# First layer of a two-layer attention kernel: first image taken by pieces, rounded parts of the next image in groups 3 to 6, output product in two halves, queries turned two groups ahead

**Profile.** The page is one execution under the profiler, slowest core; times in us unless marked ns, Lnnn a source line. Parts: engine busy times, 40 slices in busy tenths (PEclk is TensorE's granted clock), DMA queues, the critical chain, the costliest instruction groups (busy, mean ns, idle before and its releaser), DMA issues. The chain is left out here.

```text
span 2340.9 us, 31988 instructions
## 1 busy us (share of the span) xinstructions
PE 2131.3 (91%) x12680; PEld 1511.7 (65%) x12680; DVE 1383.4 (59%) x2042; ACT 833.8 (36%) x1807; POOL 581.7 (25%) x495
## 2 busy tenths in 40 slices
PE   6999999999699899999999999999999999999810
PEld 6888888889566466666666666666666666665500
DVE  4667766767307838556565683864756558380452
ACT  4434444343244233332342333333334233333142
POOL 2233122321221422222232332222223233212000
PEclk9999999999899899999999999999999999999865
DMA  2201222020376864865686586487568658646578
GB/s 106 81 38 44 82 82 81 1 81 41 126 259 224 286 217 160 289 230 210 226 280 210 182 282 220 168 289 235 194 249 272 212 186 274 225 174 222 232 325 360
DMA packets 137412, 448.15 MB, mean 191 GB/s; under 512 B 6960, under 2 KB 105904, under 8 KB 119216
## 3 DMA queue, kind: packets, MB, share of 16 engines
q1 hardware_dynamic: 136112, 427.24, 51.4%
q0 software_dynamic: 1152, 18.87, 1.9%
HBM read 271.30 MB, written 174.78 MB: 191 GB/s over the span
## 5 line engine op out<-in xcount | busy, mean ns | idle before, releaser
L745 PE MATMUL cv<-work,wc 128*64 128x288 f32 x4608 | 619.2, 413 | 15.5 <-DMA work<-scratch_padded 8.9
L1091 POOL TENSOR_TENSOR wc<-taps 128x512 f32<-128x512 f32 x288 | 369.2, 1310 | 798.4 <-PE cv L745 788.5
L745 PEld LDWEIGHTS cv<-work,wc 128*64 128x64 f32 x4608 | 306.6, 136 | 260.3 <-issue 39.3
L726 PE MATMUL pj<-x,wqkv 128*128 128x288 f32 x1536 | 389.8, 410 | 19.7 <-DMA x<-scratch_x 19.7
L726 PEld LDWEIGHTS pj<-x,wqkv 128*128 128x128 f32 x1536 | 288.9, 191 | 113.6 <-issue 39.2
L1149 DVE SCALAR_TENSOR_TENSOR spun<-work,spun 128x1152 f32<-128x1152 f32 x240 | 348.5, 1457 | 0.0
L1143 DVE STREAM_SHUFFLE spun<-work 128x1152 f32<-128x1152 f32 x240 | 345.7, 1447 | 0.1
L955 ACT ACTIVATE work<-cv 128x288 f32<-128x288 f32 x384 | 158.3, 412 | 507.3 <-PE cv L745 492.0
L936 ACT COPY work<-pj 128x288 f32<-128x288 f32 x384 | 154.0, 401 | 289.0 <-PE pj L726 288.4
L408 POOL TENSOR_TENSOR qs<-qs,qrc 128x512 f32<-128x512 f32 x72 | 75.3, 1051 | 428.3 <-DVE qrc L458 428.3
L1143 DVE LOAD_MASK_SELECT spun<-work x240 | 3.3, 14 | 284.4 <-DMA work<-scratch_phases 275.9
(11 more groups left out here) (112 smaller groups left out, 3056.6 us busy)
## 6 DMA issues: line engine op xcount, KB each, us to landing
work<-scratch_padded SPq DMA_DIRECT2D x48, 2599.5 KB, 10.6
scratch_padded<-work SPq DMA_DIRECT2D x48, 1300.0 KB, 6.9
scratch_phases<-work SPq DMA_DIRECT2D x96, 576.0 KB, 5.1
work<-scratch_phases SPq DMA_DIRECT2D x64, 576.0 KB, 5.2
x<-scratch_x SPq DMA_DIRECT2D x9, 2304.0 KB, 10.3
scratch_x<-xs SPq DMA_DIRECT2D x8, 2304.0 KB, 6.9
q<-scratch_phases SPq DMA_DIRECT2D x32, 576.0 KB, 5.5
xs<-in_x SPq DMA_DIRECT2D x7, 2304.0 KB, 8.8
```

What stands on the lines that cost most here:

```text
L726: mm = nc.tensor.matmul(pj[:, c % 2, :PLANE], wqkv[:, kc, u, :], x1[:, kc, c * PLANE:(c + 1) * PLANE], start=(kc == 0), stop=(kc == CT - 1))
L745: mm = nc.tensor.matmul(cv[64 * b:64 * b + 64, j % 2, :PLANE], wc[:, 2 * j + b, dy].rearrange("p c o -> p (c o)"), window, start=(dy == 0) ...
L1091: op = nc.gpsimd.tensor_tensor(wc[:, blocks, dy], taps[:, u % 2, blocks, 0:DIM].rearrange("p g (c o) -> p g c o", o=1).to_broadcast([P, HB ...
```

**Starting point.**

| what | value |
|---|---|
| time, median of 3 runs | 2342.22 us (2340.42 to 2342.70) |
| profiled execution | 2342.65 us, span 2340.9 us |
| TensorE busy | 2131.3 us, 91% of the span |
| VectorE busy | 1383.4 us, 59% |
| ScalarE busy | 833.8 us, 36% |
| GpSimd busy | 581.7 us, 25% |
| mean granted TensorE clock, whole span | 0.957 |

**Reference program.**

```python
def _L0_conv_ref(x, Wk, bk, Wq, bq, Wv, bv, Wp, bp):     # HEADS = 8
    keys = _conv1x1(x, Wk, bk).reshape(n, HEADS, hk, hw)
    queries = _conv1x1(x, Wq, bq).reshape(n, HEADS, hk, hw)
    values = _conv1x1(x, Wv, bv).reshape(n, HEADS, hv, hw)
    keyS = jax.nn.softmax(keys, axis=3)
    queryS = jax.nn.softmax(queries, axis=2)
    context = jnp.einsum('nhkp,nhvp->nhkv', keyS, values)
    attended = jnp.einsum('nhkv,nhkp->nhvp', context, queryS)
    out = _conv1x1(attended.reshape(n, vc, h, w), Wp, bp) + x
```

**Change tried.**

- TensorE no longer waits for the small weights and for the whole first image: each of the first six key groups waits for the pieces that it reads, and the small weights are waited for after the key groups. VectorE instead of GpSimd makes `xlo` of the first image.
- ScalarE rounds the next image behind token groups 3 to 6 instead of 5 to 8.
- The output product's halves go to two banks (`kx[:, 1]` and `qv[:, 2]`), each with its own count; `mthi`, `mtlo` and the first output group take them half by half, and the first group's loops over `m` and `kc` are swapped (in all groups).
- TensorE turns the queries of group g + 2 ahead of output group g, group 2 ahead of the first one.

```diff
+        def mbank(h):
+            return kx[:, 1, 0:C] if h == 0 else qv[:, 2, 0:C]
...
         @block.tensor
         def _(pe):
-            pe.wait_ge(w_in, 16 * NW)
             pe.wait_ge(w_hi, 1)
             pe.wait_ge(w_lo, 1)
...
                 def key_group(g):
                     m, c = g // NCH, g % NCH
+                    if n == 0 and m == 0:
+                        pieces = -(-(c + 1) * CHUNK // PIECE)
+                        pe.wait_ge(hi_ready, pieces)
+                        pe.wait_ge(lo_ready, pieces)
...
                     wait_count(pe, q_added, n * NPAIR + g - 1)
+                    if g == 1:
+                        wait_count(pe, mtlo_ready, n * CT)
...
-                    if g == 0:
-                        pe.wait_ge(mthi_ready, (n + 1) * CT)
-                        pe.wait_ge(mtlo_ready, (n + 1) * CT)
                     if g >= 2:
                         pe.wait_ge(x1_done, n * NPAIR + g - 1)
-                    for m in range(CT):
-                        for kc in range(CT):
+                    for kc in range(CT):
+                        if g == 0:
+                            pe.wait_ge(mthi_ready, n * CT + kc + 1)
+                            pe.wait_ge(mtlo_ready, n * CT + kc + 1)
+                        for m in range(CT):
                             mm = product3(kx[:, g % 2, m * PAIR:(m + 1) * PAIR],
                                           tuple(a[:, kc, m * P:(m + 1) * P] for a in (mthi, mtlo)),
-                                          tuple(a[:, g % 2, kc, :] for a in (qnhi, qnlo)), kc == 0, kc == CT - 1)
+                                          tuple(a[:, g % 2, kc, :] for a in (qnhi, qnlo)), kc == 0 and m == 0,
+                                          kc == CT - 1)
                     mm.then_inc(x_filled, 1)
 
-                pe.wait_ge(hi_ready, (n + 1) * PIECES)
-                pe.wait_ge(lo_ready, (n + 1) * PIECES)
+                if n:
+                    pe.wait_ge(hi_ready, (n + 1) * PIECES)
+                    pe.wait_ge(lo_ready, (n + 1) * PIECES)
                 for g in range(NK):
                     key_group(g)
+                if n == 0:
+                    pe.wait_ge(w_in, 16 * NW)
...
                 pe.wait_ge(ctx_masked, n + 1)
                 for h in range(CT):
-                    mm = nc.tensor.matmul(kx[:, 1, h * C:(h + 1) * C], ctxm[:, h], wp[:, h],
-                                          start=True, stop=True, skip_group_check=True)
-                mm.then_inc(m_filled, 1)
+                    nc.tensor.matmul(mbank(h), ctxm[:, h], wp[:, h],
+                                     start=True, stop=True, skip_group_check=True).then_inc(m_filled, 1)
                 for g in range(NPAIR):
-                    if 1 <= g < NPAIR - 1:
-                        turn_queries(g + 1)
+                    if g < NPAIR - 2:
+                        turn_queries(g + 2)
                     x1_group(g)
...
-                    if nxt and 5 <= g < 5 + PIECES:
-                        if g == 5:
+                    if nxt and 3 <= g < 3 + PIECES:
+                        if g == 3:
                             wait_count(act, qv_filled, n * NPAIR)
-                        high(split_input(act, par, it), g - 5)
+                        high(split_input(act, par, it), g - 3)
...
-                act.wait_ge(m_filled, n + 1)
                 act.wait_ge(rk_ready, n + 1)
                 wait_count(act, mtlo_ready, n * CT)
                 wait_count(act, x_filled, n * NPAIR)
                 for h in range(CT):
-                    nc.scalar.activation(mthi[:, h], kx[:, 1, h * C:(h + 1) * C], ACT.Copy, scale=rk[:, h:h + 1]
+                    act.wait_ge(m_filled, n * CT + h + 1)
+                    nc.scalar.activation(mthi[:, h], mbank(h), ACT.Copy, scale=rk[:, h:h + 1]
                                          ).then_inc(mthi_ready, 1)
...
-            for s in range(PIECES):
-                low(0, 0, s)
...
             nc.vector.tensor_tensor(wlo[:], wkqv[:], whi[:].bitcast(F32), ALU.subtract).then_inc(w_lo, 1)
+            for s in range(PIECES):
+                dve.wait_ge(hi_ready, s + 1)
+                nc.vector.tensor_tensor(piece(xlo, 0, s), piece(xs, 0, s), piece(xhi, 0, s).bitcast(F32),
+                                        ALU.subtract).then_inc(lo_ready, 1)
...
-                dve.wait_ge(mthi_ready, (n + 1) * CT)
                 for h in range(CT):
-                    nc.vector.scalar_tensor_tensor(out=mtlo[:, h], in0=kx[:, 1, h * C:(h + 1) * C], scalar=rk[:, h:h + 1],
+                    dve.wait_ge(mthi_ready, n * CT + h + 1)
+                    nc.vector.scalar_tensor_tensor(out=mtlo[:, h], in0=mbank(h), scalar=rk[:, h:h + 1],
                                                    in1=mthi[:, h].bitcast(F32), op0=ALU.mult, op1=ALU.subtract
                                                    ).then_inc(mtlo_ready, 1)
```

**Effect.** Run time went down by 1.8%.

The changed kernel takes 2300.25 us (median, 2298.52 to 2302.05) against 2342.46 us of the kernel before: ratio 0.9818, 95% interval 0.9802 to 0.9834, 42.2 us less. The profiled span fell from 2340.9 to 2298.5 us.

A forecast was written before the change was run, and what follows sets the result against it. TensorE was taken as nearly always busy in the first layer, so only its idle and low-clock stretches there could go; the second layer only starts earlier. 8 + 6.5 + 14 + 11 = 39.5 us gave 2303 us, between 2291 and 2316.

The forecast's parts named there:

- the clock: First layer, around the end of the token groups in seven images: time lost at TensorE's low clock, 11 us back.
- the first wait: Between token and output groups: TensorE's wait for ekT falls from 14.3 us in all to 0.9 per image, 6.5 us back.
- the product: Between token and output groups: TensorE's wait for mtlo, 16.0 us in all, falls to 2, 14 us back.
- the start: Kernel's beginning: TensorE begins near 9.7 instead of 18.58 us, less 0.9 for the small weights, 8 us back.
- The way to a slower kernel: First layer: rounding behind groups 3 to 6 stalls ScalarE on the load or delays ekT; 2354 us, slower given 0.02.

**Why the prediction was right, and which of its terms were off.**

The forecast was 2303 us, faster by 39.5 us; measured were 2300.25 us, faster by 42.2. The direction was right; the sum came close partly by luck, because errors of both signs met: of the gain in the first layer the clock gave 7.6 us more than forecast and the first wait 0.9 more, the product 3.0 less and the start 1.4 less.

**Main cause.** In the first layer TensorE stood twice per image between the token groups and the output groups, 1.9 us for a tile that ScalarE still had to evict (ekT) and 2.0 us for the split output product (mtlo), and behind such waits its granted clock fell from 1.00 to 0.50, the 1.2 GHz level, thirteen times in eight images. The change cut the waits to 0.9 and 0.5 us, and the clock stayed at 1.00 in all eight images. The last store of the layer left 43.5 us earlier (572.82 instead of 616.33 us): 18.6 us of it is clock, 18.4 the two waits and what goes with them, 6.6 the start. The earlier rounding put alone into the old kernel took it from 2346.21 to 2320.06 us and the last store 20.1 us earlier, so it is the largest single part. The second layer, the same code, gave nothing (1724.6 against 1725.7 us).

**The clock, forecast 11 us, measured 18.6.** The mechanism was right and its size was wrong by arithmetic. Windows of 20 us showed 0.91 for the first image and 0.83 for six; the full-speed time lost in them is 20 x 0.09 = 1.8 and 20 x 0.17 = 3.4 us, and I wrote half of each. The windows of the kernel before around the first and the second product are

```profile
60.00:80.00 20.00, 15.99 (x105) 14.39 (x104) 11.58 (x24) 9.05 (x14) 13.68 (x8) 0.91 0.00 0
136.00:156.00 20.00, 16.08 (x97) 14.87 (x96) 10.42 (x21) 7.51 (x12) 13.46 (x7) 0.83 0.00 1
```

The right bound was 1.8 + 6 x 3.4 = 22.2 us, and 18.6 came back. The difference does not lie in the two long waits: the second one of the second image ended at 150.91 us, and the clock was at 1.00 until about 151.4. A part lies in a short stand of TensorE that the table of waits does not list: four turns of queries take 0.44 us where more work follows at once and 0.68 us right ahead of the output product, and at the low clock they took 0.86 us there, so 0.2 us of it cost nothing. The rest was not traced. That the clock follows TensorE's waits more than the load of the other engines is shown: with the early rounding put alone into the old kernel, GpSimd was as busy as ever (12.2 to 13.5 of 20 us around three images with a fall, 12.5 around one without), the first wait fell to 0.9 us, and the falls went from thirteen to three. With the late rounding and all the rest of the change, the second wait at 0.5 us, there were four. Either wait shortened alone removed most falls, and both together removed all.

The Trainium skill, page "TensorE: Matmul & The Clock Gate", section "HAM oscillation — how this bites in real kernels", describes waits that bring TensorE's clock down once per tile and counts half of the time at the low clock as lost. By that rule the 20 us at 0.91 would cost an estimated 1.8 us; the runs with early rounding alone and with late rounding alone measured 1.46 and 1.64 us for one fall, a little less.

**The wait for ekT, forecast 6.5 us, measured 7.4.** The step in the forecast was that ScalarE's rounding of the next image stood ahead of the last evictions, and that the last image, which has no rounding, showed what remains, 0.9 us. It remained to the tenth; 1.06 us came back in each of seven images. The forecast's own seven times 1.0 us make 7, not 6.5.

**The product, forecast 14 us, measured 11.0.** I let the wait for mtlo fall from 16.0 to 2 us in all. It fell to 3.7 us, and 1.4 us of a new wait came up where the last two output groups have no turned queries left to put between them. With the halves of the product in one bank and under one count, all else changed, the images were 1.17 us longer; with the queries turned one group ahead instead of two, 0.26 us. So the halves made about 9.4 and the turns about 2.1 us of this term; bank and count were not changed one by one.

**The start, forecast 8 us, measured 6.6 in the compared profiles.** TensorE began 8.2 us earlier, as forecast within a microsecond (10.39 us; I had 9.7). What I missed is that the first matmuls of a run go at half rate for a while, and this while was longer in the changed kernel's profile (5.7 us, against 3.0 in the kernel before): that costs about 1.3 of the 1.6 us between 8.2 and 6.6, and a wait of 0.34 us for an eviction by ScalarE the rest. Over all profiles the old start reached the token groups at 32.6 to 34.1 us and the new one at 24.5 to 26.0, so 8.6 us by the means; the forecast of 8 lies between the two readings. Giving the first image's xlo back to GpSimd, pieces kept, cost 1.1 to 2.1 us of it. A piece took GpSimd 2.6 us and VectorE about 1.45 (10.38 and 5.80 us for four). The Trainium skill, page "GPSIMD Engine Reference", section "Engine selection", puts GpSimd at about twice VectorE's time for two-input elementwise work; here it was 1.8 times.

**The way to a slower kernel**, forecast as 6 us lost in each of seven images, was that the earlier rounding would wait for the next image's load or delay the token groups. Neither happened: with the rounding moved alone, the only waits of TensorE between its start at 18.65 us and 570 us were those two, at 0.9 and 2.0 us.

**What stays open.** My picture of when the clock falls did not hold in detail. With waits of 0.9 and 2.0 us in every image it fell in the first, fourth and seventh; with 1.9 and 0.5 us in every other one; with 0.9 and 1.6 in none. The sum of the waits doesn't decide it, since 2.4 us brought it down and 2.9 in another kernel's image didn't. Images with the same waits differ, so something besides the length of the waits decides. The falls that recur do so at even distances: with the early rounding alone they begin at 76.0, 291.1 and 506.1 us, with the late rounding at 62.0, 205.4, 348.8 and 492.1 us. So the moment at which a wait comes may count beside its length. No run tested this, and the cause stays open.

**What to carry to other kernels.**

Look behind each wait of TensorE at the granted clock of the next few microseconds: here two waits of about 2 us per image, 30.3 us of standing still in the layer, cost another 18.6 us in clock, and shortening one of them by 1 us removed ten of thirteen falls. To convert a window's clock into time, multiply its length by one minus the clock, and take that as the upper bound: here it was 22.2 us, and 18.6 came back. What of the low clock lies in waits costs nothing. Where a kernel's later part varies by some microseconds from run to run, read small terms from the distance of like instructions in the changed part, not from the total.

**What the runs showed of the hardware.**

- The first matmuls of the kernel run at half rate while the granted clock's column shows 1.00. In the changed kernel's trace the matmuls of 384 columns start 0.32 us apart until about 16.1 us and 0.17 us apart from there on:

```profile
13.08 0.52 PE L203 MATMUL kx<-xhi,wlo 128*128 128x384 f32 x1
13.40 0.52 PE L201 MATMUL kx<-xhi,whi 128*128 128x384 f32 x1
...
16.29 0.34 PE L202 MATMUL kx<-xlo,whi 128*128 128x384 f32 x1
16.46 0.34 PE L203 MATMUL kx<-xhi,wlo 128*128 128x384 f32 x1
```

```profile
12.00:14.00 2.00, 2.00 (x8) 2.00 (x7) 1.86 (x2) 1.15 (x1) 0.00 (x0) 1.00 1.18 430
```

- How long this lasts differs between profiles of the same start: from the first matmul on 3.0 us in the kernel before and 6.2 us in the same kernel with the early rounding alone, whose start is the same code; 5.7 us in the changed kernel and 3.0 us in the changed kernel with the halves together, again with the same start.
- Eight equal images with equal waits can differ in the clock in a regular pattern: every third image with waits of 0.9 and 2.0 us, every second with 1.9 and 0.5 us.
